# Attention phase: moving GpSimd's weight splits and row sums to ScalarE and VectorE

## The diff under test

GpSimd no longer splits the four pieces and no longer adds rows. ScalarE makes the high part of pieces 0 to 3 in units 23, 28, 33 and 38, between `rect` of the following unit and its own exponential; VectorE makes the low parts in units 25, 30, 35 and 40, behind `weigh`. VectorE adds the finished rows of the pair before in two units of each later round of 20 (numbers 7 and 12 of the round), and the last two tiles at the phase's end. The first tile needs no addition.

```diff
-    def pair(self, pool, i):
-        for t in range(2 * i, 2 * i + 2):
-            if t:
-                if t > 1:
-                    pool.wait_ge(self.s_sum, t - 1)
-                first = self.y[:, 0, :] if t == 1 else self.sums[:, :]
-                pool.tensor_tensor(self.sums[:, :], first, self.y[:, t, :], ALU.add).then_inc(self.s_sum, 1)
+    def tile(self, dve, t):
+        if t:
+            if t > 1:
+                dve.wait_ge(self.s_sum, t - 1)
+            first = self.y[:, 0, :] if t == 1 else self.sums[:, :]
+            dve.tensor_tensor(self.sums[:, :], first, self.y[:, t, :], ALU.add).then_inc(self.s_sum, 1)
...
         def _(pool):
...
-            for n in range(len(mixed.w.pieces)):
-                mixed.w.split(pool, n)
-            for i in range(NP):
-                pool.wait_ge(s_on, HP * (i + 1))
-                added.pair(pool, i)
...
         def _(act):
...
                 if n + 1 < TOTAL:
                     rect(n + 1)
+                if n >= NU and n % UNITS == 3 and n // UNITS - HP < len(mixed.w.pieces):
+                    mixed.w.high(act, n // UNITS - HP)
                 act.wait_ge(s_r, n + 1)
...
         def _(dve):
...
                 if m == 9 and i + 1 < NP:
                     early.queries_low(dve, i + 1)
+                if n >= NU and n % UNITS == 0 and 1 <= n // UNITS - HP <= len(mixed.w.pieces):
+                    mixed.w.low(dve, n // UNITS - HP - 1)
+                if n >= NU and n % NU in (7, 12):
+                    dve.wait_ge(s_on, HP * i)
+                    added.tile(dve, 2 * (i - 1) + n % NU // 12)
...
             out(TOTAL - 1)
             divide(TOTAL - 1)
+            dve.wait_ge(s_on, HP * NP)
+            for t in range(NT - 2, NT):
+                added.tile(dve, t)
```

## The program it belongs to

```python
def _exphormer_attn(x, edge_index, Wq, Wk, Wv):      # 8 heads of 64
    Q, K, V = (x @ Wq), (x @ Wk), (x @ Wv)           # reshaped to heads
    score = exp(clip(einsum('ehd,ehd->eh', K[src], Q[dst]) * scale, -5.0, 5.0))
    wV = segment_sum(V[src] * score, dst)
    Z = segment_sum(score, dst)
    return wV / (Z + 1e-06)
...
h = x + h_attn
mean = jnp.mean(h, axis=0)
var = jnp.mean(jnp.square(h - mean), axis=0)
return (h - mean) * jax.lax.rsqrt(var + 1e-05) * bn_gamma + bn_beta
...
xn = _layernorm(x, axis=-1)
x = x + _L0_gnn_ref(xn, edge_index, ...) + _L0_mix_ref(xn[None], L0_mix_w_qkv, ...)[0]
x = x + _L0_ffn_ref(_layernorm(x, axis=-1)[None], ...)[0]
xn = _layernorm(x, axis=-1)
x = x + _L1_gnn_ref(xn, edge_attr_512, ...) + _L1_mix_ref(xn[None], ...)[0]
x = x + _L1_ffn_ref(_layernorm(x, axis=-1)[None], ...)[0]
```

## Where the time went without the edit

| | |
|---|---|
| time, median of 3 | 1588.85 us (1585.09 to 1594.04) |
| profiled execution | 1586.52 us, span 1584.7 us, granted TensorE clock 0.943 |
| PE, DVE, ACT, POOL busy over the span | 1387.6, 937.6, 578.0, 149.7 us |
| `weigh` with `counts`, L1064, DVE x160 | 115.7 us busy, mean 766 ns |
| `rect`, L1040, ACT x100 | 108.9 us busy, mean 1089 ns |
| exponential, L1051, ACT x100 | 112.0 us busy, mean 1121 ns |

### One profiled run, no edit

How to read it: one execution, slowest core, us unless ns; L and a number is a source line. 1 busy time by engine, 2 the same in 40 slices (tenths; PEclk the granted TensorE clock), 3 DMA queues, 4 the chain that set the end, 5 groups by cost and what they waited for, 6 DMA issues and landing times. The chain is left out here.

```text
span 1584.7 us, 29159 instructions
## 1 busy us (share of the span) xinstructions
PE 1387.6 (88%) x10530; PEld 1019.3 (64%) x10530; DVE 937.6 (59%) x2198; ACT 578.0 (36%) x889; POOL 149.7 (9%) x127
## 2 busy tenths in 40 slices
PE   4898999999789999949996799998799999993587
PEld 1455555555556676638886688886688867772565
DVE  5876666757187777736477544332575944676332
ACT  2111111111468989825332232221344333443332
POOL 0000000000140000033504400000000030101000
PEclk9999999999889999979998899999799999996699
DMA  8977777777120000020041000000200322100101
GB/s 270 313 267 250 270 253 261 260 270 254 58 84 2 2 2 2 2 73 0 1 163 54 1 1 1 1 1 1 85 1 2 95 57 57 36 1 1 54 27 39
DMA packets 87203, 141.54 MB, mean 89 GB/s; under 512 B 21690, under 2 KB 23226, under 8 KB 87082
## 3 DMA queue, kind: packets, MB, share of 16 engines
q1 hardware_dynamic: 82056, 128.43, 24.7%
q10 hardware_dynamic: 5026, 11.46, 2.2%
HBM read 131.62 MB, written 8.24 MB: 88 GB/s over the span
## 5 line engine op out<-in xcount | busy, mean ns | idle before, releaser
L385 PE MATMUL banks<-raw,oh_d 128*64 128x512 f32 (+1 forms) x720 | 190.3, 602 | 30.0 <-DMA raw<-in_edge_attr_dram 29.9
L299 DVE TENSOR_SCALAR oh_s<-iota_s,src_f 128x1250 bf16<-128x1250 f16 x360 | 195.1, 542 | 0.6 <-issue 0.6
L297 DVE TENSOR_SCALAR oh_d<-iota_s,dst_f 128x64 f32<-128x64 f16 x360 | 89.8, 249 | 97.5 <-PE banks L385 65.6
L1064 DVE SCALAR_TENSOR_TENSOR er<-er,counts 125x500 f32<-125x500 f32 x160 | 115.7, 766 | 50.3 <-ACT er L1051 40.9
L380 PEld LDWEIGHTS banks<-oh_s,oh_d 128*64 128x64 bf16 (+1 forms) x1080 | 65.7, 112 | 122.8 <-issue 106.3
L380 PE MATMUL banks<-oh_s,oh_d 128*64 128x418 bf16 (+1 forms) x1080 | 130.8, 346 | 12.3 <-DVE oh_s L299 12.3
L1040 ACT ACTIVATE er<-banks,five 125x1000 f32<-125x1000 f32 x100 | 108.9, 1089 | 40.8 <-PE banks L986 38.3
L999 PE MATMUL banks<-er,vs 125*32 125x250 f32 x1600 | 106.5, 384 | 12.2 <-DVE er L1064 12.1
L1051 ACT ACTIVATE er<-er,five 125x1000 f32<-125x1000 f32 x100 | 112.0, 1121 | 0.0
L385 PEld LDWEIGHTS banks<-raw,oh_d 128*64 128x64 f32 (+1 forms) x720 | 51.9, 137 | 52.4 <-issue 37.2
L579 PE MATMUL banks<-moe_v2h,moe_ht 128*125 128x512 f32 x240 | 81.5, 415 | 0.0
(11 more groups left out here) (494 smaller groups left out, 3406.4 us busy)
## 6 DMA issues: line engine op xcount, KB each, us to landing
raw<-in_edge_attr_dram SPq DMA_DIRECT2D x360, 256.0 KB, 5.9
edge_counts<-cst ACTq DMA_DIRECT2D x5, 610.4 KB
gn_cin<-edge_counts SPq DMA_DIRECT2D x10, 305.2 KB
rows_x<-in_x_dram ACTq DMA_DIRECT2D x10, 250.0 KB
edge_sums<-es ACTq DMA_DIRECT2D x10, 250.0 KB
gn_ein<-edge_sums SPq DMA_DIRECT2D x10, 250.0 KB
out_dram<-rows_z SPq DMA_DIRECT2D x10, 250.0 KB
counts<-edge_counts SPq DMA_DIRECT2D x4, 610.4 KB
```

Source lines behind the costliest of these rows:

```text
L297: dve.tensor_scalar(oh_d[:, c, 0:hi - lo], iota_s[:, t * P + lo:t * P + hi], dst_f[:, ds(g, 1)], None, ALU.is_equal)
L299: dve.tensor_scalar(oh_s[:, c, 0:N], iota_s[:, 0:N], src_f[:, ds(g, 1)], None, ALU.is_equal).then_inc(s_oh[c], 8)
L385: ins = pe.matmul(banks[lo:hi, 4 * s + 3, :], oh_d[:, 2 * j + w, 0:hi - lo], raw[:, NS * half + 2 * j + w, :], start=start, stop=stop, ski ...
L1064: dve.scalar_tensor_tensor(a, a, HI, cnt, ALU.min, ALU.mult).then_inc(s_p, 1)
```

## Timing with the edit

The kernel needs nearly the same time, 0.48% less.

The changed kernel took 1582.4 us (median of 11 runs, 1576.01 to 1586.67) against 1590.4 us of the kernel before (11 runs): ratio 0.9952, interval 0.9935 to 0.9969, 8.0 us less. A second comparison gave 1579.81 us (6 runs) against 1589.47 us, ratio 0.9923, interval 0.9895 to 0.9951. It is faster; the two intervals share 0.9935 to 0.9951, so the gain is known only to a few microseconds. The traces show its parts more sharply.

The account below looks back on a forecast made before the run. GpSimd's splits and VectorE's products were taken to slow each other, and the products feed TensorE. Terms of -8.5, -1.3 and +1.5 us summed to -8.3 us, giving 1580.5 us, range 1575 to 1586.5.

Parts of the forecast that it names:

- splits off GpSimd: Early attention, while GpSimd splits the next phase's weights: 9.5 us lost, of which the change takes 8.5 us back.
- last two additions: End of attention: GpSimd's last two row additions take 2.60 us alone, on VectorE 1.24; 1.3 us saved.
- new work on ScalarE and VectorE: Attention: four casts on ScalarE, 1.5 us charged of 4.2; VectorE idles 11 us in 42 and hides its share.
- earlier additions off GpSimd: Attention: seven earlier row additions of 0.62 us move to VectorE, which hides them; no gain counted.
- That discount: Early attention: 8.5 us taken back of the 9.5 lost, because VectorE's own work stands thickest there.
- way of ending slower: Attention: each addition stands in the unit's chain, 4.2 us on ScalarE and 9.1 on VectorE against 9.8 won; 1592.4 us, slower 0.03.

## Review

### Why the prediction was right

The prediction said 1580.5 us with a range of 1575 to 1586.5, faster; 1582.4 us was measured against 1590.4, a ratio of 0.9952 (0.9935 to 0.9969), and 0.9923 (0.9895 to 0.9951) in a second comparison. It gave a gain of over 0.5% a chance of 0.58 and a change within 0.5% one of 0.39; the two comparisons, 0.48% and 0.77%, leave that open. Its 1580.5 was counted from 1588.85 us, the median of three runs, where eleven gave 1590.4: that is most of the 1.9 us between forecast and measurement.

The main cause: as GpSimd split the next phase's weights it held up VectorE's products of scores and edge counts, and TensorE waits for these products. A product takes 0.67 us undisturbed and up to 2.85 us beside the splits. The phase runs in 100 units, numbered from 0. With the splits on GpSimd the stretch from the start of unit 12 to that of unit 17 took 22.09 and 24.06 us in two traces; without them 12.03 us in both. With the splits alone put back on GpSimd these units took 24.22 us. With the splits put back but started later, after the sixth head pair, the loss came later, 6.9 us in units 39 to 45. With GpSimd writing zeros for 18.14 us, which reads nothing, units 12 to 17 took 12.02 us. The Trainium skill says why in "SBUF — State Buffer", section "Who interferes with whom": a VectorE instruction with two inputs in SBUF contends with a GpSimd instruction that reads SBUF, not with one that only writes it. The runs agree: products and subtractions with two SBUF inputs were stretched, while `divide`'s four steps (0.86 us) and the copy out of the banks (0.67 us), each with at most one tensor in SBUF as input, were not, though GpSimd was splitting beside them.

This rests on the traces, one or two of each kernel, in which undisturbed units 12 to 17 repeat within 0.02 us. The medians of whole runs scatter too much to show it: with the splits put back the ratio to the kernel before was 0.997 (0.9948 to 0.9992), with them put back later 0.9939 (0.9915 to 0.9964), and both overlap the first one of the changed kernel.

Term by term, where a gain is positive:

| term | said | measured |
|---|---|---|
| splits off GpSimd | 8.5 us | 10.1 and 12.0 us in two pairs of traces |
| last two additions | 1.3 us | 1.25 us |
| new work on ScalarE and VectorE | -1.5 us | -1.8 us |
| earlier additions off GpSimd | no gain counted | 1.9 us |
| sum | 8.3 us | 11.5 and 13.4 us in the traces, 8.0 us between medians |

- **The splits.** From 3.6 units lost in 18 us and a wait of 1.5 us behind them the prediction read a loss of 9.5, and then took 1.0 off, since VectorE's own work stands thickest there. That discount was the error: undisturbed, VectorE has 10.13 us of work in the 12.03 us of units 12 to 17 and keeps up. The 9.5 was itself near the smaller of two losses. Counting lost units took in both parts of that loss: of 10.1 us TensorE waited for 6.6, and 3.5 were the same 194 matmuls at a granted clock of 0.85 in place of 1.00. How much is lost varies from trace to trace: in the second, with 12.0 us lost, that clock was 0.79.
- **The end of the phase.** Two additions on VectorE took 1.42 us, not 1.24, and from the last unit's `rect` (ScalarE's first step) to the next phase 13.34 us became 12.09.
- **The price.** Of 4.2 us of casts and 4.9 us of subtractions 1.8 us were not hidden: about units 30 to 41 the changed kernel gave up 1.3 us of its lead over the kernel before, although one addition off GpSimd gave 0.47 there, while the kernels without the new casts and low parts gave up nothing. Most of what stayed, 1.4 us, came at unit 35, behind the third cast, and some 0.4 behind the second; the loss behind the first and the fourth was made good within the next units. No run moved the casts or the subtractions alone, so which of them cost it is not shown. The prediction's way of ending slower, in which none of the new work hides and 13.3 us are added, did not come about.
- **The earlier additions.** The prediction counted them as work that VectorE could hide and missed that on GpSimd they had stretched products as well, up to 1,764 ns. With the splits put back but the additions left on VectorE, the lead over the kernel before grew by 0.47 us at units 31, 51, 71 and 89: 1.9 us. With the additions alone put back on GpSimd attention was 4.03 us longer than after the change; 0.98 of these were lost ahead of any addition, and the other 3.05 hold the 1.25 at the end.

The two large errors, 1.6 us or more on the splits and 1.9 us on the earlier additions, lie on one side, so the traces show more than the sum. That the first medians, 8.0 us apart, fall so near the 8.3 is partly luck, by scatter; the second ones are 9.7 us apart.

### What to carry to other kernels

Work on an idle GpSimd is not free where VectorE's products with two SBUF inputs feed the engine that sets the pace: 17.6 us of splitting cost 10 to 12 us here and 6.9 where VectorE was less loaded, and the same work spread over ScalarE and VectorE cost 1.8. Look at the longest time of an instruction, not only at its mean: shortest, median and longest of 662, 673 and 2,845 ns tell the story at a glance. Before work moves, compare stretches with and without the suspect; and when the whole scatters by several microseconds, measure the phase by the starts of an instruction that runs once per unit.

### What the runs showed of the hardware

GpSimd's zeros, 128x1024 in about 1.0 us each (18.14 us for 18), left VectorE's products as they were (682 ns at most), where its casts and subtractions of the same size tripled them: with the splits put back later five took 10.66 us, in a stretch in which VectorE counts as busy 10.00 of 10.00 us. Such a wait hides in the busy time. That later splits, with VectorE less loaded, still lost 6.9 us was more than its spare time (30.76 of 42 us busy) had suggested.

The slowing is mutual, as the prediction had it. In the kernel before, two additions of GpSimd took 2.60 us alone at the phase's end and 3.34 beside the products:

```profile
547.10 3.34 POOL L853 TENSOR_TENSOR bn_sums<-bn_sums,rows_y 125x512 f32<-125x512 f32 x2 [44.62 <-DVE rows_y L1086]
```

TensorE pays twice. Its waits for the products up to 475 us, before and after (in all, times, longest):

```profile
PE banks L999 <- DVE er L1064: 11.1, 4, 4.2
```

```profile
PE banks L993 <- DVE er L1060: 4.6, 2, 4.3
```

The longest of each, 4.2 and 4.3 us, is the wait for the first product, while the edge counts land; the rest of the 11.1 came with the splits. Behind these waits of the kernel before, the granted clock in the 4 us from 471, when TensorE was busy again, was 0.76, a mean over the levels of 1.2 and 2.4 GHz; in the trace after it was 1.00. In units 12 to 17 that lower clock cost 3.5 us beside 6.6 of waiting.
